# More buffers for the expert stage's row numbers, evicted rows, loaded rows and weights

**Profiler page.** The page is one execution under the profiler, slowest core; times in us unless marked ns, Lnnn a source line. Parts: engine busy times, 40 slices in busy tenths (PEclk is TensorE's granted clock), DMA queues, the critical chain, the costliest instruction groups (busy, mean ns, idle before and its releaser), DMA issues.

```text
span 1120.3 us, 22407 instructions
## 1 busy us (share of the span) xinstructions
PE 735.7 (66%) x6949; PEld 545.0 (49%) x6949; DVE 616.3 (55%) x2355; ACT 377.9 (34%) x851; POOL 469.9 (42%) x754
## 2 busy tenths in 40 slices
PE   1576766767776776767767765149898998988000
PEld 0254444444444444445444444048887888887000
DVE  5177677677767777776677666401112111111798
ACT  1143333333323333333333332035455554554000
POOL 8013344343344344333333333625454555555222
PEclk9999888898888888897898887569999999999555
DMA  5232322323223223232232230145555655554454
GB/s 185 49 76 72 74 52 69 73 56 79 58 56 85 53 65 77 51 84 59 56 85 52 57 76 15 39 139 211 183 205 186 215 206 189 206 203 148 141 169 140
DMA packets 132686, 120.20 MB, mean 107 GB/s; under 512 B 16193, under 2 KB 117636, under 8 KB 132630
## 3 DMA queue, kind: packets, MB, share of 16 engines
q1 hardware_dynamic: 123478, 101.37, 31.3%
q0 software_dynamic: 9152, 18.15, 4.7%
HBM read 44.39 MB, written 32.09 MB: 68 GB/s over the span
## 4 chain that ended last, share of the span: by engine, by line
DVE 32%; PE 22%; issue 16%; POOL 16%; DMA 7%; ACT 2%; SPq 2%; DVEq 1%; POOLq 1%
PE pO L1000 8%; DVE nmax L675 7%; DVE O L667 7%; POOL xs L503 6%; DVE PTl L693 4%; POOL rstd L511 3%; DMA zs<-zrow,dst 3%; DMA area<-wall 3%; PE pT L987 3%; PE pS L987 3%; PE pS L931 2%; DVE y_new L759 2%; POOL Y L497 2%; DVE shift L678 1%; PE pC L944 1%
## 5 line engine op out<-in xcount | busy, mean ns | idle before, releaser
L547 POOL DMA_INDIRECT zs<-zrow,dst x142 | 139.7, 984 | 60.6 <-issue 57.9
L503 POOL DMA_INDIRECT xs<-y_new,pos x128 | 129.0, 1008 | 60.3 <-issue 34.9
L1000 PE MATMUL pO<-area 128*128 128x128 f32 x1136 | 150.2, 282 | 0.0
L497 POOL TENSOR_TENSOR Y<-xin,out_bias 128x128 f32 (+1 forms) x64 | 30.1, 472 | 275.8 <-DVE pos L701 245.8
L1000 PEld LDWEIGHTS pO<-area 128*128 128x128 f32 x1136 | 138.4, 192 | 1.7
L813 DVE TENSOR_SCALAR dst<-dst_f 128x2 uint32<-128x2 f32 x71 | 12.6, 177 | 221.5 <-DMA zs<-zrow,dst 185.1
L575 ACT COPY yT<-pM 128x128 f32<-128x128 f32 x64 | 17.0, 266 | 234.8 <-PE pM L896 232.3
L928 PE MATMUL pM<-ident,shift 128*128 128x128 bf16 x64 | 15.2, 238 | 122.3 <-DVE where L689 118.1
L675 DVE TENSOR_REDUCE nmax<-pS 128x16 f32<-128x1024 f32 x64 | 78.4, 1225 | 17.2 <-PE pS L873 15.3
L595 ACT ACTIVATE E<-pS 128x1024 f32<-128x1024 f32 x64 | 65.6, 1024 | 53.1 <-PE pS L931 53.1
L693 DVE TENSOR_TENSOR PTl<-pT,PTh 128x1024 f16<-128x1024 f32 x64 | 77.9, 1218 | 3.1 <-ACT PTh L589 3.1
(11 more groups left out here) (149 smaller groups left out, 1781.2 us busy)
## 6 DMA issues: line engine op xcount, KB each, us to landing
area<-wall SPq DMA_DIRECT2D x71, 546.0 KB
VB<-vwin SPq DMA_DIRECT2D x64, 264.0 KB
area<-xs SPq DMA_DIRECT2D x71, 132.0 KB
vwin<-v_nat SPq DMA_DIRECT2D x32, 264.0 KB, 2.2
area<-k_nat SPq DMA_DIRECT2D x512, 8.0 KB
area<-zs SPq DMA_DIRECT2D x32, 256.0 KB, 3.0
xin<-x SPq DMA_DIRECT2D x32, 128.0 KB, 2.3
out<-area SPq DMA_DIRECT2D x16, 256.0 KB, 2.2
```

Source lines behind the costliest of these rows:

```text
L503: nc.gpsimd.indirect_dma_start(xs, bass.IndirectOffsetOnAxis(ap=pos[:, slot, k:k + 1], axis=0), y_new[:, slot, :], None).then_inc(rows_out ...
L547: nc.gpsimd.indirect_dma_start(zs, bass.IndirectOffsetOnAxis(ap=dst[:, u, n:n + 1], axis=0), zrow[:, u, n, :], None, bounds_check=TOPK * T ...
L1000: last = nc.tensor.matmul(o, G[:, u, c, n * P:(n + 1) * P], wts2[:, c, :], start=False, stop=c == FC - 1)
```

**Old kernel.**

| | us |
|---|---|
| runs (3): lowest, median, highest | 1112.71, 1114.08, 1114.53 |
| profiled execution, its own time | 1122.2 |
| its span | 1120.3 |
| PE busy in the span | 735.7 (66%) |
| DVE busy | 616.3 (55%) |
| POOL busy | 469.9 (42%) |
| ACT busy | 377.9 (34%) |

**Computes.**

```python
logits = xf @ gate_w
top_w, top_idx = jax.lax.top_k(logits, 2)
top_w = softmax(top_w)
combine = zeros((t, 8)).at[arange(t)[:, None], top_idx].add(top_w)
h = gelu(einsum('td,edf->tef', xf, w1) + b1, approximate=False)   # d = 128, f = 512
y = einsum('tef,efd->ted', h, w2) + b2
out = einsum('ted,te->td', y, combine)
x = layernorm(x + out)
```

**Change tried.** The change gives the rings of the expert stage more buffers and lets SP load further ahead.

- `dst` has four buffers (`DBUFS`) in place of two, `zrow` three (`ZROWS`) in place of two, `xg` three (`XBUFS`) in place of two, `wbuf` four (`WBUFS`) in place of three. `dst_f` keeps two. The semaphores become one for each buffer.
- `xg` and `zrow` now lie in `w_raw`, the tile that held the unscaled first-layer weights and is free by then; the fourth weight buffer takes room in `area`.
- DVE's `dst` of slot g waits for the scatter of slot g - 4, where it was g - 2; ACT's `zrow` copy of slot z for that of slot z - 3, where it was z - 2.
- SP's row load of slot s waits for `dst_f` of slot s - 3 (was s - 2), the weight load for the second layer of slot s - 4 (was s - 3). The order becomes rows 0, weights 0, rows 1, and then for each s weights s + 1, rows s + 2.
- POOL's product into `turn` and its wait are gone.

```diff
-WBUFS = 3
+WBUFS, XBUFS, DBUFS, ZROWS = 4, 3, 4, 3
...
-        xg = late(2 * NH * ROW, "p (b n c) -> p b n c", b=2, n=NH)
+        raw_words = w_raw[:, :, :].rearrange("p e f -> p (e f)")
+        xg = raw_words[:, 0:XBUFS * NH * ROW].rearrange("p (b n c) -> p b n c", b=XBUFS, n=NH)
...
-        dst = sb("dst", [P, 2, NH], U32)
-        zrow = sb("zrow", [P, 2, NH, D])
+        dst = sb("dst", [P, DBUFS, NH], U32)
+        zrow = raw_words[:, XBUFS * NH * ROW:XBUFS * NH * ROW + ZROWS * NH * D].rearrange("p (b n d) -> p b n d", b=ZROWS, n=NH)
...
-                    reach(sp, dstf_done, s - 1)
-                    sp.dma_start(xg[:, s % 2, :, :], xs[bass.ds(row, NT), :].rearrange("(n p) c -> p n c", p=P)).then_inc(xg_in[s % 2], 16)
+                    reach(sp, dstf_done, s - XBUFS + 1)
+                    sp.dma_start(xg[:, s % XBUFS, :, :], xs[bass.ds(row, NT), :].rearrange("(n p) c -> p n c", p=P)).then_inc(xg_in[s % XBUFS], 16)
...
             load_rows(0)
+            load_weights(0)
+            load_rows(1)
             for s in range(SLOTS):
-                load_rows(s + 1)
-                load_weights(s)
+                load_weights(s + 1)
+                load_rows(s + 2)
...
-                    reach(pool, turn_done, j)
-                    nc.gpsimd.tensor_tensor(turn[:, :], neg_half[:, :], neg_half[:, :], ALU.mult).then_inc(turn_done, 1)
...
-                    reach(act, zs_out[v], 16 * NH * (z // 2))
-                    nc.scalar.copy(zrow[:, v, :, :].rearrange("p n d -> p (n d)"), pO[:, v, 0:NH * D]).then_inc(z_done, 1)
+                    reach(act, zs_out[v], 16 * NH * (z // ZROWS))
+                    nc.scalar.copy(zrow[:, v, :, :].rearrange("p n d -> p (n d)"), pO[:, u, 0:NH * D]).then_inc(z_done, 1)
...
-                    reach(dve, zs_out[w], 16 * NH * (g // 2))
+                    reach(dve, zs_out[(g - DBUFS) % ZROWS], 16 * NH * ((g - DBUFS) // ZROWS + 1) if g >= DBUFS else 0)
                     reach(dve, dstf_done, g + 1)
-                    nc.vector.tensor_scalar(dst[:, w, :], dst_f[:, w, :], float(TOKENS), None, ALU.mult).then_inc(dst_done, 1)
+                    nc.vector.tensor_scalar(dst[:, g % DBUFS, :], dst_f[:, w, :], float(TOKENS), None, ALU.mult).then_inc(dst_done, 1)
```

More of the change, by code:

```diff
@@ L142, in build @@
         neg_half = sb("neg_half", [P, 1])
-        turn = sb("turn", [P, 1])
         rstd = sb("rstd", [P, 2, 1])
@@ L275, in build @@
         wb_in = [sem(f"wb_in_{n}") for n in range(WBUFS)]
-        xg_in = [sem("xg_in_even"), sem("xg_in_odd")]
+        xg_in = [sem(f"xg_in_{n}") for n in range(XBUFS)]
         xgT_full = sem("xgT_full")
@@ L285, in build @@
         dst_done = sem("dst_done")
-        turn_done = sem("turn_done")
-        zs_out = [sem("zs_out_even"), sem("zs_out_odd")]
+        zs_out = [sem(f"zs_out_{n}") for n in range(ZROWS)]
         z_in = [sem("z_in_even"), sem("z_in_odd")]
@@ L429, in _ @@
             load_rows(0)
+            load_weights(0)
+            load_rows(1)
             for s in range(SLOTS):
-                load_rows(s + 1)
-                load_weights(s)
-            for n in range(2):
-                sp.wait_ge(zs_out[n], 16 * NH * ((SLOTS + 1 - n) // 2))
+                load_weights(s + 1)
+                load_rows(s + 2)
+            for n in range(ZROWS):
+                sp.wait_ge(zs_out[n], 16 * NH * ((SLOTS + ZROWS - 1 - n) // ZROWS))
             zs_t = zs.rearrange("(k t p) d -> p k t d", k=TOPK, p=P)
@@ L538, in scatter @@
                 if in_steps(j):
-                    u = j % 2
+                    u, v = j % DBUFS, j % ZROWS
                     reach(pool, dst_done, j + 1)
                     reach(pool, z_done, j + 1)
-                    reach(pool, turn_done, j)
-                    nc.gpsimd.tensor_tensor(turn[:, :], neg_half[:, :], neg_half[:, :], ALU.mult).then_inc(turn_done, 1)
                     for n in range(NH):
-                        nc.gpsimd.indirect_dma_start(zs, bass.IndirectOffsetOnAxis(ap=dst[:, u, n:n + 1], axis=0), zrow[:, u, n, :], None,
-                                                     bounds_check=TOPK * TOKENS - 1, oob_is_err=False).then_inc(zs_out[u], 16)
+                        nc.gpsimd.indirect_dma_start(zs, bass.IndirectOffsetOnAxis(ap=dst[:, u, n:n + 1], axis=0), zrow[:, v, n, :], None,
+                                                     bounds_check=TOPK * TOKENS - 1, oob_is_err=False).then_inc(zs_out[v], 16)
             expert_steps(scatter)
@@ L613, in expert @@
                 if in_steps(z):
-                    v = z % 2
+                    u, v = z % 2, z % ZROWS
                     reach(act, z_full, z + 1)
-                    reach(act, zs_out[v], 16 * NH * (z // 2))
-                    nc.scalar.copy(zrow[:, v, :, :].rearrange("p n d -> p (n d)"), pO[:, v, 0:NH * D]).then_inc(z_done, 1)
+                    reach(act, zs_out[v], 16 * NH * (z // ZROWS))
+                    nc.scalar.copy(zrow[:, v, :, :].rearrange("p n d -> p (n d)"), pO[:, u, 0:NH * D]).then_inc(z_done, 1)
                 g = s - 1
@@ L802, in expert_low @@
                     reach(dve, dst_done, s - 1)
-                    nc.vector.scalar_tensor_tensor(out=dst_f[:, u, :], in0=xg[:, u, :, C_E1], scalar=expert[:, s:s + 1],
-                                                   in1=xg[:, u, :, C_ID], op0=ALU.not_equal, op1=ALU.add).then_inc(dstf_done, 1)
+                    nc.vector.scalar_tensor_tensor(out=dst_f[:, u, :], in0=xg[:, s % XBUFS, :, C_E1], scalar=expert[:, s:s + 1],
+                                                   in1=xg[:, s % XBUFS, :, C_ID], op0=ALU.not_equal, op1=ALU.add).then_inc(dstf_done, 1)
                     reach(dve, xh_done, s + 1)
@@ L970, in expert @@
                 if in_steps(s):
-                    reach(pe, xg_in[s % 2], 16 * (s // 2 + 1))
+                    reach(pe, xg_in[s % XBUFS], 16 * (s // XBUFS + 1))
                     reach(pe, xl_done, s)
                     for n in range(NH):
-                        last = nc.tensor.transpose(pC[:, n * P:(n + 1) * P], xg[:, s % 2, n, 0:D], ident[:, :])
+                        last = nc.tensor.transpose(pC[:, n * P:(n + 1) * P], xg[:, s % XBUFS, n, 0:D], ident[:, :])
                     last.then_inc(xgT_full, 1)
```

**Forecast.** PE was taken to bound the expert stage, losing 37.2 us to waits. Savings of 26.9 (`xl`), 10.3 (weights) and 1.4 (end) make 38.6, less 1.6 is 37.0; from 1114.08 that gives 1077 us, range 1074 to 1088.

**Outcome.** The kernel now needs 2.7% less time.

The changed kernel takes 1083.62 us (median of 4 runs, 1081.61 to 1086.40), the kernel before 1114.3 us (median of 4, 1112.71 to 1115.90). The ratio is 0.973, 95% interval 0.970 to 0.975: faster by 30.7 us. The forecast was 1077, its range 1074 to 1088, so the time is inside, 6.6 us above the forecast.

A forecast was written before the change was run, and what follows sets the result against it.

The forecast's parts named there:

- What bounds the stage: Expert stage: PE bounds it, 3.535 us a step without waits; 67 steady steps take 236.8 us, where 274.06 were profiled.
- The wait behind `xl`: PE's transposes wait for `xl`, behind `dst` waiting for a scatter's landing; four row-number buffers save 26.9 us.
- Weights, further ahead: PE's first layer waits for weights; four buffers and earlier loads give 7.0 us for landing and save 10.3 us.
- The values of nothing: Third evicted-row and loaded-row buffers, SP's own time and, in the steady part, removing `turn`: each saves 0.
- The start: First weight load earlier, second row load later: between 0.9 us saved and 0.6 lost, value 0.
- The end: Behind step 70: a PE wait of 1.0 us goes and the last scatter starts about 0.4 earlier, saving 1.4 us.
- Scatters in the denser traffic: Rival: scatter landings pass 8.1 us, ACT's copy waits, the 26.9 us stay, time 1104; chance 0.05.
- The slower rival: Row loads behind weights land later than 5.4 us, a step takes (1.65 + L) / 2; L = 6.9 gives 1127; chance 0.03.
- the last step of the sum: The 37.0 us saving, read from the profiled 1122.2 us execution, was taken from the 1114.08 us median: 1077.1.
- The 1.6 us held back for stalls that stay: Taken off the summed 38.6 us for some two or three late landings, leaving a saving of 37.0.
- weight waits that stay: Rival: only `xl` waits go, weight landings lengthen past 7.0 us, the 10.3 us stay, time 1087; chance 0.09.
- The combine stage: Same instructions as before, so the same cost; merely shifted by 37 us.

The follow-up runs named there:

- e2: The kernel before with four row-number buffers alone: 1095.84 us, ratio 0.988.
- e3: The changed kernel with two row-number buffers again: 1099.72 us, ratio 0.991.
- e1: The kernel before, unedited, run and profiled again: 1107.38 us, ratio 0.999.
- e6: The changed kernel with two buffers for evicted rows: 1084.26 us, ratio 0.975.
- e7: The changed kernel with two buffers for loaded rows: 1085.46 us, ratio 0.975.
- e8: The changed kernel with SP's old order (rows s + 1, weights s): 1083.66 us, ratio 0.974.
- e12: The changed kernel with POOL's product into `turn` put back: 1085.18 us, ratio 0.975.
- e10: The changed kernel with G, wbuf, zin, zsum and yout at their old places, 528 words higher: 1084.82 us, ratio 0.975.
- e4: The changed kernel, unedited, run and profiled again: 1086.52 us, ratio 0.979.
- e5: The changed kernel with three weight buffers: 1133.55 us, ratio 1.019 to the kernel before.
- e11: The kernel before with four row-number buffers and four weight buffers, nothing else: 1085.46 us, ratio 0.975.

**Why the prediction was right, and where it was not.**

**What bounds the stage** was right. PE without waits sets 3.535 us a step, and the steady part of 67 steps came out at 236.73 us for the 236.8 worked out.

**The wait behind `xl`** was right: with four row-number buffers alone it is gone (e2), with two it stays (e3). The model, that a landing may take 2.8 us with two buffers, fits e1 roughly: the landing of 3.80 us makes PE wait 0.80, where the model gives 1.0. The longest wait for `xl` there is 1.4.

**Weights, further ahead** was right in kind and too small in share. The sum gave it 10.3 of 38.6, 27%. It has 9.5 of 22.9, 41%. Waits for weights hardly change between executions, 8.4 and 6.5 us of idle in the two steady parts of before, while those for `xl` went from 19.5 to 10.0; so in an ordinary execution their share is larger.

**The values of nothing**, for the third evicted-row buffer, the third loaded-row buffer, SP's time and `turn`, were right for the steady part (e6, e7, e8, e12). The start was right within what can be seen: steps 0 to 3 take 10.86 and 9.93 us against 10.36 in both profiles of before, and 12.93 in e10, where a row load came 0.91 us late and PE ran longer at the 1.2 GHz level. The end gave less than the 1.4 us of the sum: from step 70's transposes to the combine stage it is 19.0 us before and 18.2 after, 0.9 less.

**Scatters in the denser traffic** did not take clearly longer to land, as a rival had feared. By the records of the scatters' semaphores the second DMA of a scatter lands 2.28 us behind its start in the median, and at most 4.60 us (at 821.00), where before it is 2.26 and 5.25; in e4 the longest is 3.85 and in e1 3.80. The DMA share rose from 0.57 to 0.69. All of this is well within the 8.1 and 9.9 us that the prediction gave the two waits. DVE waits for a scatter once in the stage, behind the last transposes, for slot 66, whose second DMA started at 983.53 and landed 3.2 us later:

```profile
983.53 0.98 POOL L546 DMA_INDIRECT zs<-w_raw,dst  x1 [0.30 <-issue]
...
986.75 0.17 DVE L812 TENSOR_SCALAR dst<-dst_f 128x2 uint32<-128x2 f32 x1 [1.55 <-DMA zs<-w_raw,dst]
```

This `dst` is the last and has no transposes ahead of it that DVE would wait for, so it comes early, and PE does not feel it.

**The slower rival** was rightly held small for this kernel, and e5 shows that its mechanism is real. With four weight buffers the rows take at most 4.5 us in the profile after, near the 4.3 that the prediction worked out and below the 5.4 that they have. The Trainium skill's rule in "DMA: Bandwidth & Descriptors", "Queues, rings and completion order", was cited for it, that one issuing engine's DMAs are taken up in order. The trace of e5 agrees: the rows land 0.36 us or more behind the weights issued ahead of them, in all 70 pairs. SP's own queue, in which a row load that waits for nothing stood behind a weight load that waited, adds to that. The rival's price was too high: it set two steps equal to 1.65 + L. That time runs from the end of a second layer, and PE's waits stand ahead of the transposes, so the step that holds this second layer has to be counted in: three steps take 3.53 + 1.65 + L. With L = 6.9 that is an estimate of 4.03 us a step, no slower than the 4.09 of before.

**The term that was mis-sized** is the last step of the sum, "I take the same saving from that". The 37.0 were read from one execution, which took 1122.2 us, 8 above the median, and I took the 8 for something outside the change. It was, as far as the profiles tell, the change's own subject. The rest of the time, outside the steady part, is 848.1 us in that execution and 845.8 in e1; over all 14 profiles it is 844.9 to 850.7, mean 848.1. With that mean, and this is an estimate, since the execution at the median was not profiled, the kernel before at its median of 1114.3 had a steady part of about 266.2, a loss of 29.5 us, and at 1109.2 beside e1 to e4 one of 261.1, a loss of 24.4. Measured were 30.7 and 22.7. So the term was mis-sized by its base: the mechanism takes away every stall of the steady part, and by these numbers an ordinary execution loses 22 to 30 us there, not 37. The 1.6 us held back for stalls that stay were not needed either, since none stayed. That the time is inside the range is in part luck: the high end, 1088, was put there for weight waits that stay, which did not happen, and it covered this error. For the changed kernel the same sum gives 848.1 + 236.7 = 1084.8 against 1083.6 and 1086.5 measured. I could have had this number from before: its own time less 37.2 is 1085.0, and that is what a kernel without stalls takes whatever the stalls of the execution were.

**The combine stage** was said to cost the same. It costs 1.1 us more in the profiles, 77.78 for 76.64, by the new places of its tiles (e10); the times cannot show so little.

**What to carry to other kernels.**

When a change takes away all of a stage's stalls, work out the new time from the stage's free period plus the rest, not as a saving from the median: the profiled execution may have had more stalls than others, and the time without stalls does not depend on them. A ring of buffers is worth its count of steps against a latency, so ask for each ring which landing it must cover and when its waiter's waiter feels it; here two rings of four carried all of the gain, and the other two gave nothing that could be measured. In an in-order queue a load that waits for nothing inherits the wait of the load ahead of it and, in e5, its landing too, so that moving loads ahead is only safe if the one in front may leave early.

**What the runs showed of the hardware.**

- The place of tiles in SBUF, with nothing else changed (e10 against the changed kernel), moves DMA landings. With the combine stage's input tile starting at word 2576 of `area` in each partition, the 256 KB loads of `zs` land in a median of 3.0 us and the 256 KB stores of `out` in 2.2 (before, e1, e10, e11); at word 2048 they take 3.2 and 2.4 (changed, e4, e12). The combine stage is 76.3 to 76.9 us with the one in five profiles and 77.8 to 78.3 with the other in nine. What about the place does it was not tried.
- Removing an instruction from POOL gave no time where POOL is idle ahead of it. With `turn` (e12) the scatter's first DMA starts 0.86 us behind the end of ACT's copy (862.29 to 863.15), with the product in between:

```profile
861.92 0.37 ACT L621 COPY w_raw<-pO 128x256 f32<-128x256 f32 x1
...
862.42 0.19 POOL L548 TENSOR_TENSOR turn<-neg_half 128x1 f32<-128x1 f32 x1 [0.53 <-issue]
863.15 0.99 POOL L550 DMA_INDIRECT zs<-w_raw,dst  x1 [0.54 <-issue]
```

  Without it (changed) it starts at 862.11, 0.85 behind the copy's end at 861.26:

```profile
860.89 0.37 ACT L617 COPY w_raw<-pO 128x256 f32<-128x256 f32 x1
...
862.11 0.98 POOL L546 DMA_INDIRECT zs<-w_raw,dst  x1 [1.26 <-DVE dst L812]
```

- The profile puts that last wait of POOL down to DVE's `dst`, though the `dst` that this scatter needs had been written two steps earlier, and what it needed was ACT's copy.
- In the first profile of before, PE stood still three times for over 2 us in the steady part: 2.39 us ahead of 795.81, 2.56 ahead of 858.53 and 2.53 ahead of 935.17. Behind the first and the third the clock was at the 1.2 GHz level for about 3 us; behind the second it was not (that step took 3.56 us). In e5 the clock fell too, behind a wait of 2.16 us, though not behind one of 1.91 ahead of 845.31. So a stall of this length costs some 1.5 us more or not, and its length alone does not say which. In e1 the longest wait for `xl` was 1.4 us, and the clock stayed at 2.4 GHz for the whole steady part.
